# A four-stage transformer block in float32: in the last stage both normalisations go from VectorE to ScalarE, and the steps of a tile are spread over more turns

## The chip, the cores and the metric

The kernel runs on one core of a Trainium2 chip. The metric is the device time of one launch in microseconds. Every time below comes from the profile of one execution of the kernel before, or from its timed runs.

The engines are TensorE (PE in the rows; PEld is its weight load), VectorE (DVE), ScalarE (ACT), GpSimd (POOL) and SyncE (SP), which here issues all DMAs.

## The reference

The input x is 4 x 2048 rows of 512 numbers. Cut to what matters:

```python
x1 = x + attention(layernorm(x)) @ Wo            # 16 heads
x2 = (x1 - mean(x1)) / sqrt(var(x1) + 1e-5)
y = x2 + sigmoid(x2 @ gate_w + gate_b) * broadcast
out = x1 + (y - mean(y)) * rsqrt(var(y) + 1e-6) * out_gamma + out_beta
```

`broadcast` is one row of 512 per batch, computed by a small feed-forward network from the last row of that batch. The attention's scores, normalisations and everything else are in float32.

## The kernel before, in words

The program has four parts, one behind the other: `project` (first norm, q, k and v), `attend`, `think` (the small network, one row per batch) and `gate_all`, the last stage, which alone is changed. The last two are called from `conclude`.

`gate_all` works on 64 tiles of 128 rows by 512 columns. Rows lie on the 128 partitions. The stage loads four tiles at a time (a chunk, two buffers) and does everything else tile by tile. Products that need float32 accuracy are three matmuls on a high and a low part. For tile m the steps are:

- PE `project` (L1604): 12 matmuls give attention @ Wo in `ps_y`
- DVE `first` (L1513, L1515): x1 = ps_y + x, then its statistics; `moments(0)` (L1522) aggregates them to mean and variance
- POOL `invert(0)` (L1468, L1471): variance + eps, then the power -0.5, one number per partition
- DVE `normalise` (L1529): x2, by subtracting the mean and multiplying
- PE `turn` (L1614): four transposes of x2 into `ps_t`; ACT `high` (L1582) and DVE `low` (L1535) split the result into two parts
- PE `gates` (L1622, L1625): the bias and 12 matmuls into `ps_g`; ACT `sigmoid` (L1589)
- POOL `gate_bc` (L1488): gate times broadcast, into `gated`
- DVE `add_x2` (L1543, L1545): adds x2 to `gated`, then the statistics; `moments(1)` (L1522); POOL `invert(1)` (L1468, L1471)
- DVE `normalise2` (L1553) into `normed`; POOL `scale` (L1493): times gamma
- POOL `add_beta` (L1480): x1_beta = x1 + beta; DVE `add_up` (L1565): result = normed + x1_beta; SP stores it (L1439)

The order is written out by hand. Every engine runs turns, one per tile, and in turn t each step works on tile t minus its lag. `stages` is the list of (lag, step) of one engine, and its order in the list is the order within a turn. On DVE:

```python
TURN, GATE, NORM, OUT = 1, 2, 3, 4
stages = ((0, first), (TURN, low), (NORM, add_x2), (0, moments(0)), (OUT, add_up), (NORM, moments(1)),
          (0, normalise), (NORM, normalise2))
```

On POOL a turn is invert(0) of tile t, invert(1) of t-3, add_beta of t-1, scale of t-3, gate_bc of t-2. On PE it is project of t, turn of t-1, gates of t-2. Turns 0 to 7 and 56 to 63 are written out, turns 8 to 55 run in a hardware loop (`Fori`) of eight turns a pass, and `rest` adds the last turns for the steps with a lag.

Engines meet only through semaphores. An engine takes its instructions in order, so that a wait holds everything behind it. Buffers turn by tile number: x1, x2, x1_beta and result have four, gate, gated and normed two, each PSUM tensor two.

Of the kernel before, what the change touches and what calls it, by code (L numbers as in the profile page):

```python
# [11 lines left out]
P = 128  # L12
# [7 lines left out]
RT = CH // P  # L20
# [1314 lines left out]
def gate_all(nc, x, att_scr, gate_b, out_gamma, out_beta, out, wg_hi, wg_lo, ident, bc_scr, attT, x_in, loaded):  # L1335
# [10 lines left out]
    TURN, GATE, NORM, OUT = 1, 2, 3, 4  # L1346
    with ctx:  # L1347
# [6 lines left out]
        x1_beta = sb("x1_beta", [P, 4, D])  # L1354
        x2 = sb("x2", [P, 4, D])
# [3 lines left out]
        gated = sb("gated4", [P, 2, D])  # L1359
        normed = sb("normed4", [P, 2, D])  # L1360
# [5 lines left out]
        minus_half = sb("minus_half4", [P, 1])  # L1366
# [11 lines left out]
        eps_ready = [sem(f"eps_ready4{w}") for w in range(2)]  # L1378
        rstd_ready = [sem(f"rstd_ready4{w}") for w in range(2)]
# [11 lines left out]
        def staged(stages):  # L1391

            def body(i):
                for r in range(R):
                    for lag, stage in stages:
                        if positive(R * i + r - lag + 1):
                            stage(i + (r - lag) // R, (r - lag) % R)
            return body

        def rest(stages):  # L1400
            for late in range(max(lag for lag, _ in stages)):
                for lag, stage in stages:
                    if lag > late:
                        r = R + late - lag
                        stage(N - 1 + r // R, r % R)

        @block.sync
        def _(sp):
# [3 lines left out]
            def load(i, r):  # L1412

                if r % RT or (is_last(i, N) and r == RT):
                    return
                i, par = i + (r // RT + 1) // 2, (r // RT + 1) % 2
                n = 2 * i + par
                if positive(RT * (n - 1)):
                    sp.wait_ge(x1_ready, RT * (n - 1))
                load_chunk(sp, n, par, x, att_scr, attT, x_in, loaded)  # L1420

            def load_bc(i, r):

                if r % RT or (is_last(i, N) and r == RT):
                    return
                load_bc_chunk(i + (r // RT + 1) // 2, (r // RT + 1) % 2)

            def load_bc_chunk(i, par):
# [12 lines left out]

            load_bc_chunk(0, 0)
            stages = ((0, load), (OUT, store), (GATE, load_bc))
            peeled(sp, staged(stages), N)
            rest(stages)
# [4 lines left out]
        def _(pool):  # L1450
            pool.memset(minus_half[:, :], -0.5).then_inc(const_ready, 1)
            for w, value in enumerate((LN_EPS, FFN_EPS)):
                pool.memset(eps[:, w:w + 1], value).then_inc(const_ready, 1)
            pool.memset(pick[:, :].bitcast(F32), 0.0).then_inc(const_ready, 1)
            pool.wait_ge(const_ready, 4)
            for row in (0, 32):
                pool.memset(pick[row:row + 1, :].bitcast(F32), 1.0).then_inc(const_ready, 1)
            pool.wait_ge(const_ready, 6)
            pool.wait_ge(vec_loaded, 48)

            def invert(w):
                def stage(i, r):
                    m, v = R * i + r, r % 4
                    pool.wait_ge(mom_ready[w], m + 1)
                    if positive(m - 3):

                        pool.wait_ge((x2_ready, normed_ready)[w], m - 3)
                    pool.tensor_tensor(eps_var[:, v, w:w + 1], mom[:, v, w, 1:2], eps[:, w:w + 1], ALU.add)\  # L1468
                        .then_inc(eps_ready[w], 1)
                    pool.wait_ge(eps_ready[w], m + 1)  # L1470
                    pool.tensor_tensor(rstd[:, v, w:w + 1], eps_var[:, v, w:w + 1], minus_half[:, :], ALU.pow)\  # L1471
                        .then_inc(rstd_ready[w], 1)
                return stage

            def add_beta(i, r):
                m, v = R * i + r, r % 4
                pool.wait_ge(x1_ready, m + 1)
                if positive(m - 3):
                    pool.wait_ge(result_ready, m - 3)
                pool.tensor_tensor(x1_beta[:, v], x1[:, v], beta[:, :], ALU.add).then_inc(x1_beta_ready, 1)  # L1480

            def gate_bc(i, r):
                m, u = R * i + r, r % 2
                pool.wait_ge(bc_loaded[r // RT], 16 * (i + 1))
                pool.wait_ge(gate_ready, m + 1)
                if positive(m - 1):
                    pool.wait_ge(normed_ready, m - 1)
                pool.tensor_tensor(gated[:, u], gate[:, u], bc_in[:, r // RT], ALU.mult).then_inc(gated_ready, 1)  # L1488

            def scale(i, r):  # L1490
                m, u = R * i + r, r % 2
                pool.wait_ge(normed_ready, m + 1)
                pool.tensor_tensor(normed[:, u], normed[:, u], gamma[:, :], ALU.mult).then_inc(scaled_ready, 1)  # L1493

            stages = ((0, invert(0)), (NORM, invert(1)), (TURN, add_beta), (NORM, scale), (GATE, gate_bc))
            peeled(pool, staged(stages), N)
            rest(stages)

        @block.vector
        def _(dve):  # L1500
# [5 lines left out]
            def first(i, r):  # L1506
# [163 lines left out]
```

## Time and profile before

| | us |
|---|---|
| Median of 3 runs | 3818.44 |
| Lowest and highest run | 3817.66 and 3819.26 |
| Span of the profiled execution | 3820.3 |
| PE busy (share of the span) | 3539.2 (93%) |
| DVE busy | 2430.6 (64%) |
| POOL busy | 1943.8 (51%) |
| ACT busy | 1417.1 (37%) |

The profiled execution has no time of its own beside its span; the span, from the first to the last instruction, is 1.9 us above the median of the runs. The last stage takes about the final 550 us of it: its first x1 is made at 3286.1 us, its last result at 3817.1. The profile inspects one execution, gives each instruction a start and a duration, and says for idle time which instruction ended it. Matmuls overlap, so that PE's busy time is not a measure of how full PE is; the time from start to start is.

### The profile page before, as it was taken

How to read it: one execution, taken by the hardware profiler on the slowest of the kernel's cores; microseconds unless marked ns; L12 is line 12 of the kernel's file. 1: busy time of each engine (PE TensorE's matmuls, PEld its weight loads, DVE VectorE, ACT ScalarE, POOL GpSimd, SP SyncE). 2: the span in 40 equal slices, each digit the busy share in tenths (PEclk: the TensorE clock that was granted, in tenths of full speed). 3: DMA queues.
4: the chain of work that ended last, by engine and by line, in shares of the span. 5: the costliest groups of instructions: out<-in, count | busy, mean ns of one | idle time of the engine just before them, and what ended most of it. 6: DMA issues, size and time to landing. Idle time of an engine off the chain costs nothing. (4 is left out here: it accounts for less than half of the span.)

```text
span 3820.3 us, 62157 instructions
## 1 busy us (share of the span) xinstructions
PE 3539.2 (93%) x20716; PEld 2075.5 (54%) x20716; DVE 2430.6 (64%) x4220; ACT 1417.1 (37%) x1873; POOL 1943.8 (51%) x1276
## 2 busy tenths in 40 slices
PE   8999997999999999999999999999999984778876
PEld 6888884444554445454455545545555431466664
DVE  4333335777777677677677766767767733477776
ACT  2222221445444444444444544444444450111111
POOL 0000004466566565565656656556565660377776
PEclk9999997999999999999999999999999997899999
DMA  4554544131322313123122131322313104333442
GB/s 174 190 182 169 187 181 112 46 76 32 78 55 71 74 33 84 43 74 73 46 70 66 52 74 46 79 51 58 73 46 79 35 12 172 107 131 135 139 140 72
DMA packets 213045, 345.31 MB, mean 90 GB/s; under 512 B 19828, under 2 KB 56692, under 8 KB 212264
## 3 DMA queue, kind: packets, MB, share of 16 engines
q1 hardware_dynamic: 212776, 341.76, 30.3%
q8 instruction: 165, 2.70, 0.3%
q14 instruction: 104, 0.85, 0.1%
HBM read 205.37 MB, written 134.23 MB: 89 GB/s over the span
## 5 line engine op out<-in xcount | busy, mean ns | idle before, releaser
L800 DVE TENSOR_REDUCE maxima<-ps_side 128x1 f32<-128x512 f32 (+3 forms) x2560 | 1462.0, 601 | 528.0 <-PE ps_side L985 322.7
L750 POOL TENSOR_TENSOR probs<-probs 128x2048 f32<-128x2048 f32 (+1 forms) x320 | 1181.9, 3694 | 877.7 <-PE ps_top L1031 877.7
L896 ACT ACTIVATE probs<-ps_scores 128x1024 f32<-128x1024 f32 (+3 forms) x1280 | 1097.9, 894 | 1223.8 <-PE ps_scores L964 617.9
L985 PE MATMUL ps_side<-k_stack,q_stack 96*128 96x512 f32 (+3 forms) x2560 | 972.0, 428 | 26.1 <-DMA k_stack<-qk_scr 12.5
L985 PEld LDWEIGHTS ps_side<-k_stack,q_stack 96*128 96x128 f32 x2560 | 464.0, 192 | 693.3 <-DVE maxima L800 524.1
L964 PE MATMUL ps_scores<-q_stack,k_stack 98*128 98x512 f32 (+3 forms) x2560 | 792.0, 400 | 31.4 <-issue 28.6
L1031 PE MATMUL ps_top<-probs,v_in 128*32 128x512 f32 (+3 forms) x5120 | 601.5, 542 | 0.0
L964 PEld LDWEIGHTS ps_scores<-q_stack,k_stack 98*128 98x128 f32 x2560 | 477.5, 196 | 130.1 <-issue 59.7
L1045 PE MATMUL ps_bottom<-probs,ones 128*32 128x512 f32 (+1 forms) x2560 | 314.2, 563 | 1.7 <-POOL probs L750 1.7
L147 POOL TENSOR_TENSOR var_eps<-moments,eps 128x4 f32<-128x4 f32 x16 | 3.2, 201 | 498.7 <-DVE moments L166 498.7
L988 PE MATMUL ps_side<-mask_qk,ident_b 128*128 128x128 bf16 x1024 | 238.6, 234 | 0.0
L860 DVE RECIPROCAL inverse<-bottom 128x128 f32<-128x128 f32 x256 | 232.7, 926 | 0.6
L967 PE MATMUL ps_scores<-mask_kq,ident_b 128*128 128x128 bf16 x1024 | 232.8, 234 | 0.0
L287 PE MATMUL ps_mm<-xT_hi,w_hi 128*128 128x512 f32 x512 | 203.4, 397 | 5.0 <-DVE w_lo L197 5.0
L287 PE MATMUL ps_mm<-xT_hi,w_lo 128*128 128x512 f32 x512 | 200.7, 392 | 0.0
L287 PE MATMUL ps_mm<-xT_lo,w_hi 128*128 128x512 f32 x512 | 200.6, 392 | 0.0
L161 DVE BATCH_NORM_STATS2 stats<-x_in 128x6 f32<-128x512 f32 x64 | 39.6, 681 | 236.3 <-DMA x_in<-in_L_attn_x 236.3
L1604 PE MATMUL ps_y<-wg_hi,attT 128*128 128x512 f32 x512 | 169.3, 392 | 11.4 <-DVE bias_rows L1503 11.4
L243 ACT ACTIVATE qk_out<-ps_mm 128x512 fp32r<-128x512 f32 x128 | 76.6, 599 | 273.3 <-PE ps_mm L287 273.3
L1031 PEld LDWEIGHTS ps_top<-probs,v_in 128*32 128x32 f32 x5120 | 100.9, 108 | 127.4 <-issue 86.6
L185 DVE TENSOR_TENSOR qk_out<-ps_mm,qk_out 128x512 fp32r<-128x512 f32 x128 | 85.9, 687 | 121.6 <-ACT qk_out L243 119.6
L988 PEld LDWEIGHTS ps_side<-mask_qk,ident_b 128*128 128x128 bf16 x1024 | 101.1, 99 | 106.4 <-issue 60.5
(161 smaller groups left out, 4037.8 us busy)
## 6 DMA issues: line engine op xcount, KB each, us to landing
qk_scr<-qk_out SPq DMA_DIRECT2D x128, 512.0 KB, 2.8
q_stack<-qk_scr SPq DMA_DIRECT2D x192, 256.0 KB, 4.2
k_stack<-qk_scr SPq DMA_DIRECT2D x192, 256.0 KB, 6.1
x_in<-in_L_attn_x SPq DMA_DIRECT2D x32, 1024.0 KB, 10.7
att_scr<-att_out SPq DMA_DIRECT2D x64, 512.0 KB, 2.8
attT<-att_scr SPq DMA_DIRECT2D x32, 1024.0 KB, 8.7
v_scr<-v_out SPq DMA_DIRECT2D x64, 256.0 KB, 2.0
v_in<-v_scr SPq DMA_DIRECT2D x16, 1024.0 KB, 10.6
```

What stands on the lines that cost most here:

```text
L287: last = nc.tensor.matmul(ps_mm[:, k % BANKS], lhsT, rhs, start=(c == 0 and t == 0), stop=(c == KC - 1 and t == 2))
L750: pool.tensor_tensor(probs[:, one, :, w0:CH], probs[:, one, :, w0:CH], probs[:, other, :, w0:CH], ALU.add).then_inc(pair_summed, 1)
L800: nc.vector.tensor_reduce(maxima[:, u.step % TC, h, tb, sc + 1:sc + 2], ps_side[:, u.bank, 0:width], AX.X, ALU.max).then_inc(side_read, 1)
L860: nc.vector.reciprocal(inverse[:, cols], bottom[:, cols]).then_inc(inverse_ready, 1)
L896: nc.scalar.activation(probs[:, probs_buffer(ls, j), 2 * pair:2 * pair + 2, w0:CH], ps_scores[:, pair, :, w0:CH], ACT.Exp, scale=SCALE).th ...
L964: last = nc.tensor.matmul(ps_scores[:, pair, k, w0:CH], k_stack[0:STACK, par, h, j * P:(j + 1) * P], q_stack[0:STACK, c, h, w0:CH], start= ...
L967: last = nc.tensor.matmul(ps_scores[:, pair, k, w0:w0 + P], ident_b[:, :], mask_kq[:, :], start=False, stop=True)
L985: last = nc.tensor.matmul(ps_side[:, u.bank, 0:width], q_stack[0:QK_ROWS, c, h, tb * P:(tb + 1) * P], k_stack[0:QK_ROWS, par, h, sc * CH:s ...
L988: last = nc.tensor.matmul(ps_side[:, u.bank, width - P:width], ident_b[:, :], mask_qk[:, :], start=False, stop=True)
L1031: last = nc.tensor.matmul(ps_top[rows, w0:CH], v_in[:, par, j, rows], probs[:, probs_buffer(ls, j), h, w0:CH], start=(j == 0), stop=(j == ...
L1045: last = nc.tensor.matmul(ps_bottom[rows, w0:CH], ones[:, 0:DH], probs[:, probs_buffer(ls, j), h, w0:CH], start=(k == 0), stop=(k == STEP_ ...
L1604: last = nc.tensor.matmul(ps_y[:, r % 2], attT[:, par, a, c, (r % RT) * P:(r % RT + 1) * P], w[:, 0, c], start=(c == 0 and t == 0), stop=( ...
```

## The change

Both normalisations go to ScalarE, as an activation Identity with a scale (rstd) and a bias (shift = -mean x rstd) per partition. GpSimd makes these for two tiles at once: in turn t, `invert` handles the first norm of tile t and the second norm of tile t-5, in four instructions on two elements (times -1, plus eps, power, product).

The lags are new: normalise 1 (on ACT), turn, high and low 1, gates 2, sigmoid and gate_bc 4, add_x2 and its statistics 5, normalise2 and scale 6, add_up and store 7. add_beta is at lag 0. `one(i, r)` is an engine's turn, written in the order of the engine's instructions; `live` leaves out tiles that do not exist and `back` gives the indices of an earlier tile. x2 and x1_beta get eight buffers, gated and normed four. Now 16 turns are written out ahead of the loop, which runs turns 16 to 55, and seven turns follow the last.

```diff
-    TURN, GATE, NORM, OUT = 1, 2, 3, 4
+    NORM, TURN, GATES, BLEND, SUM, NORM2, OUT = 1, 2, 3, 4, 5, 6, 7
...
-        x1_beta = sb("x1_beta", [P, 4, D])
-        x2 = sb("x2", [P, 4, D])
+        x1_beta = sb("x1_beta", [P, 8, D])
+        x2 = sb("x2", [P, 8, D])
...
-        gated = sb("gated4", [P, 2, D])
-        normed = sb("normed4", [P, 2, D])
+        gated = sb("gated4", [P, 4, D])
+        normed = sb("normed4", [P, 4, D])
...
+            def one(i, r):
+                if r == 0 and live(i, r, 0):
+                    load(i, 1)
+                if r == RT and live(i, r, 0) and not is_last(i, N):
+                    load(i + 1, 0)
+                if live(i, r, OUT):
+                    store(*back(i, r, OUT))
+                if r % RT == 0 and live(i, r, 0):
+                    load_bc(i, r // RT)
...
+            def invert(i, r):
+
+                t, v = R * i + r, r % 4
+                ws = slice(0 if live(i, r, 0) else 1, 2 if live(i, r, SUM) else 1)
+                if live(i, r, 0):
+                    pool.wait_ge(mom_ready[0], t + 1)
+                if live(i, r, SUM):
+                    pool.wait_ge(mom_ready[1], t - SUM + 1)
...
+                pool.tensor_tensor(minus_mean[:, v, ws], mom[:, v, ws, 0], minus_one[:, ws], ALU.mult)
+                pool.tensor_tensor(eps_var[:, v, ws], mom[:, v, ws, 1], eps[:, ws], ALU.add).then_inc(eps_ready, 1)
+                pool.wait_ge(eps_ready, t + 1)
+                pool.tensor_tensor(rstd[:, v, ws], eps_var[:, v, ws], minus_half[:, ws], ALU.pow).then_inc(rstd_ready, 1)
+                pool.wait_ge(rstd_ready, t + 1)
+                pool.tensor_tensor(shift[:, v, ws], minus_mean[:, v, ws], rstd[:, v, ws], ALU.mult).then_inc(shift_ready, 1)
...
+            def one(i, r):
+                if live(i, r, BLEND):
+                    gate_bc(*back(i, r, BLEND))
+                if live(i, r, NORM2):
+                    scale(*back(i, r, NORM2))
+                if live(i, r, 0):
+                    add_beta(i, r)
+                if live(i, r, 0) or live(i, r, SUM):
+                    invert(i, r)
...
-            def normalise(i, r):
-                m, v = R * i + r, r % 4
-                dve.wait_ge(mom_ready[0], m + 1)
-                dve.wait_ge(rstd_ready[0], m + 1)
-                nc.vector.tensor_scalar(x2[:, v], x1[:, v], mom[:, v, 0, 0:1], rstd[:, v, 0:1], ALU.subtract, ALU.mult)\
-                    .then_inc(x2_ready, 1)
...
-                nc.vector.tensor_scalar(normed[:, u], gated[:, u], mom[:, v, 1, 0:1], rstd[:, v, 1:2],
-                                        ALU.subtract, ALU.mult).then_inc(normed_ready, 1)
...
-            stages = ((0, first), (TURN, low), (NORM, add_x2), (0, moments(0)), (OUT, add_up), (NORM, moments(1)),
-                      (0, normalise), (NORM, normalise2))
...
+            def one(i, r):
+                if live(i, r, OUT):
+                    add_up(*back(i, r, OUT))
+                if live(i, r, 0):
+                    first(i, r)
+                    moments_due(0, i, r, 0)
+                if live(i, r, SUM):
+                    add_x2(*back(i, r, SUM))
+                if live(i, r, 0):
+                    moments(0, i, r)
+                if live(i, r, SUM):
+                    moments_due(1, i, r, SUM)
+                if live(i, r, TURN):
+                    low(*back(i, r, TURN))
+                if live(i, r, SUM):
+                    moments(1, i, r)
...
+            def normalise(i, r):
+                m, v = R * i + r, r % 4
+                act.wait_ge(shift_ready, m + 1)
+                if positive(m - 7):
+                    act.wait_ge(sum_ready, m - 7)
+                    act.wait_ge(turned, m - 7)
+                nc.scalar.activation(x2[:, r], x1[:, v], ACT.Identity, bias=shift[:, v, 0:1], scale=rstd[:, v, 0:1])\
+                    .then_inc(x2_ready, 1)
...
+            def normalise2(i, r):
+
+                m, v, at = R * i + r, r % 4, (r + SUM) % 4
+                act.wait_ge(shift_ready, m + SUM + 1)
+                if positive(m - 3):
+                    act.wait_ge(result_ready, m - 3)
+                nc.scalar.activation(normed[:, v], gated[:, v], ACT.Identity, bias=shift[:, at, 1:2], scale=rstd[:, at, 1:2])\
+                    .then_inc(normed_ready, 1)
...
+            def one(i, r):
+                if live(i, r, BLEND):
+                    sigmoid(*back(i, r, BLEND))
+                if live(i, r, NORM2):
+                    normalise2(*back(i, r, NORM2))
+                if live(i, r, NORM):
+                    normalise(*back(i, r, NORM))
+                if live(i, r, TURN):
+                    high(*back(i, r, TURN))
...
+            def one(i, r):
+                if live(i, r, 0):
+                    project(i, r)
+                if live(i, r, TURN):
+                    turn(*back(i, r, TURN))
+                if live(i, r, GATES):
+                    gates(*back(i, r, GATES))
```

The order of instructions on three engines shows it. On VectorE, in the loop of the stage, one turn from x1 on, before:

```order
L1513 TENSOR_TENSOR x<-ps_y,x_in 128x512 [waits x1_beta_ready4,y_ready4]
L1515 BN_STATS stats<-x 128x6 [waits x1_ready4]
L1535 TENSOR_TENSOR x2T_lo<-ps_t,x2T_hi 128x512 [waits hi_ready4]
L1543 TENSOR_TENSOR gated<-gated,x 128x512 [waits gated_ready4,rstd_ready40,stats_ready40]
L1545 BN_STATS stats<-gated 128x6 [waits sum_ready4]
L1522 BN_AGGR mom<-stats 128x2
L1565 TENSOR_TENSOR result<-normed,x_beta 128x512 [waits x1_beta_ready4,scaled_ready4,stored42,rstd_ready41,stats_ready41]
L1522 BN_AGGR mom<-stats 128x2
L1529 TENSOR_SCALAR x<-x,mom,rstd 128x512 [waits rstd_ready40,mom_ready40]
L1553 TENSOR_SCALAR normed<-gated,mom,rstd 128x512 [waits result_ready4,rstd_ready41,mom_ready41]
```

and now:

```order
L1533 TENSOR_TENSOR x<-ps_y,x_in 128x512 [waits x2_ready4,x1_beta_ready4,y_ready4]
L1535 BN_STATS stats<-x 128x6 [waits x1_ready4]
L1558 TENSOR_TENSOR gated<-gated,x 128x512 [waits gated_ready4,x2_ready4,shift_ready4,stats_ready40]
L1560 BN_STATS stats<-gated 128x6 [waits sum_ready4]
L1545 BN_AGGR mom<-stats 128x2
L1552 TENSOR_TENSOR x2T_lo<-ps_t,x2T_hi 128x512 [waits hi_ready4,g_ready4,shift_ready4,stats_ready41]
L1545 BN_AGGR mom<-stats 128x2
L1567 ISA [waits x1_beta_ready4,scaled_ready4]
L1568 TENSOR_TENSOR result<-normed,x_beta 128x512 [waits stored40]
```

The last row of the second piece belongs to the next turn already (the ISA row only waits). Both normalisations (TENSOR_SCALAR) are gone, `result` has moved from the middle to the start of the turn, and x2T_lo stands behind add_x2 (`gated<-gated,x`) and ahead of the second aggregate.

On GpSimd, in the same loop, one turn before:

```order
L1468 TENSOR_TENSOR eps_var<-mom,eps 128x1 [waits x2_ready4,mom_ready40]
L1471 TENSOR_TENSOR rstd<-eps_var,minus_half 128x1 [waits eps_ready40]
L1468 TENSOR_TENSOR eps_var<-mom,eps 128x1 [waits normed_ready4,mom_ready41]
L1471 TENSOR_TENSOR rstd<-eps_var,minus_half 128x1 [waits eps_ready41]
L1480 TENSOR_TENSOR x_beta<-x,beta 128x512 [waits result_ready4,x1_ready4]
L1493 TENSOR_TENSOR normed<-normed,gamma 128x512 [waits normed_ready4]
L1488 TENSOR_TENSOR gated<-gate,bc_in 128x512 [waits normed_ready4,gate_ready4,bc_loaded40]
```

and now:

```order
L1499 TENSOR_TENSOR gated<-gate,bc_in 128x512 [waits normed_ready4,gate_ready4,bc_loaded41]
L1504 TENSOR_TENSOR normed<-normed,gamma 128x512 [waits normed_ready4]
L1491 TENSOR_TENSOR x_beta<-x,beta 128x512 [waits result_ready4,x1_ready4]
L1479 TENSOR_TENSOR minus_mean<-mom,minus_one 128x2 [waits x2_ready4,normed_ready4,mom_ready41,mom_ready40]
L1480 TENSOR_TENSOR eps_var<-mom,eps 128x2
L1482 TENSOR_TENSOR rstd<-eps_var,minus_half 128x2 [waits eps_ready4]
L1484 TENSOR_TENSOR shift<-minus_mean,rstd 128x2 [waits rstd_ready4]
```

The two pairs of eps and pow have become one block of four tiny instructions with one pow, and its first one waits for the aggregates of both norms (`mom_ready40`, `mom_ready41`). `gated` (gate_bc) is now the first large one, ahead of scale and beta add.

On ScalarE one turn has four activations, where it had sigmoid and x2T_hi:

```order
L1615 ACTIVATE gate<-ps_g 128x512 [waits gated_ready4,g_ready4]
L1623 ACTIVATE normed<-gated,shift,rstd 128x512 [waits result_ready4,shift_ready4]
L1600 ACTIVATE x<-x,shift,rstd 128x512 [waits turned4,sum_ready4,shift_ready4]
L1608 ACTIVATE x2T_hi<-ps_t 128x512 [waits g_ready4,turned4]
```

The second normalisation (of tile t-6) stands ahead of the first one (of tile t-1), and both wait for the same `shift_ready` count.

## Rows read from the trace of the kernel before

**Rows 1.** Windows: us, then busy PE, PEld, DVE, ACT, POOL; clock, DMA, GB/s

```profile
650.00:3050.00 2400.00, 2353.59 (x15171) 1195.29 (x15170) 1727.96 (x3005) 1113.37 (x1396) 1436.20 (x696) 0.99 0.24 60
3315.00:3788.00 473.00, 378.93 (x1685) 297.81 (x1684) 352.87 (x581) 69.46 (x116) 343.98 (x407) 0.98 0.38 127
```

**Rows 2.** Waits from 3315 to 3788: engine and tile, waited for, us in total, times, longest

```profile
PE ps_t L1614 <- DVE x L1529: 93.9, 55, 1.9
```

**Rows 3.** Timeline of VectorE: start, duration, engine, line, operation, idle before

```profile
3318.13 0.69 DVE L1543 TENSOR_TENSOR gated<-gated,x 128x512 f32<-128x512 f32 x1 [0.74 <-POOL gated L1488]
3318.85 0.69 DVE L1545 BATCH_NORM_STATS2 stats<-gated 128x6 f32<-128x512 f32 x1
3319.46 0.16 DVE L1522 BATCH_NORM_AGGREGATE mom<-stats 128x2 f32<-128x6 f32 x1
3319.55 0.66 DVE L1565 TENSOR_TENSOR result<-normed,x_beta 128x512 f32<-128x512 f32 x1
...
3320.99 0.55 DVE L1529 TENSOR_SCALAR x<-x,mom,rstd 128x512 f32<-128x512 f32 x1 [0.69 <-POOL rstd L1471]
3322.03 1.46 DVE L1553 TENSOR_SCALAR normed<-gated,mom,rstd 128x512 f32<-128x512 f32 x1 [0.50 <-POOL rstd L1471]
...
3326.15 0.69 DVE L1543 TENSOR_TENSOR gated<-gated,x 128x512 f32<-128x512 f32 x1 [0.74 <-POOL gated L1488]
```

**Rows 4.** Timeline of GpSimd in the same turn

```profile
3319.71 0.55 POOL L1468 TENSOR_TENSOR eps_var<-mom,eps 128x1 f32<-128x1 f32 x1 [1.61 <-DVE mom L1522]
3320.33 0.55 POOL L1471 TENSOR_TENSOR rstd<-eps_var,minus_half 128x1 f32<-128x1 f32 x1
3320.85 0.19 POOL L1468 TENSOR_TENSOR eps_var<-mom,eps 128x1 f32<-128x1 f32 x1
3321.12 0.82 POOL L1471 TENSOR_TENSOR rstd<-eps_var,minus_half 128x1 f32<-128x1 f32 x1
3321.91 1.29 POOL L1480 TENSOR_TENSOR x_beta<-x,beta 128x512 f32<-128x512 f32 x1
...
3324.82 1.29 POOL L1488 TENSOR_TENSOR gated<-gate,bc_in 128x512 f32<-128x512 f32 x1
```

**Rows 5.** Timeline of VectorE: x1 of tiles 3, 5 and 63

```profile
3300.54 0.69 DVE L1513 TENSOR_TENSOR x<-ps_y,x_in 128x512 f32<-128x512 f32 x1 [1.94 <-PE ps_y L1604]
...
3315.39 0.68 DVE L1513 TENSOR_TENSOR x<-ps_y,x_in 128x512 f32<-128x512 f32 x1
...
3788.04 0.68 DVE L1513 TENSOR_TENSOR x<-ps_y,x_in 128x512 f32<-128x512 f32 x1
```

**Rows 6.** Timeline of VectorE and GpSimd at tile 2

```profile
3292.43 1.28 POOL L1480 TENSOR_TENSOR x_beta<-x,beta 128x512 f32<-128x512 f32 x1
...
3292.59 1.41 DVE L1529 TENSOR_SCALAR x<-x,mom,rstd 128x512 f32<-128x512 f32 x1 [1.02 <-POOL rstd L1471]
```

**Rows 7.** Timeline of TensorE: a turn at full clock, and a drop

```profile
3501.01 0.66 PE L1614 MATMUL ps_t<-ident,x 128*128 128x128 f32 x4 [1.83 <-DVE x L1529]
...
3504.49 0.39 PE L1604 MATMUL ps_y<-wg_hi,attT 128*128 128x512 f32 x1
...
3506.98 0.39 PE L1604 MATMUL ps_y<-wg_hi,attT 128*128 128x512 f32 x1
...
3509.30 0.66 PE L1614 MATMUL ps_t<-ident,x 128*128 128x128 f32 x4 [1.93 <-DVE x L1529]
...
3510.72 0.63 PE L1625 MATMUL ps_g<-wg_hi,x2T_lo 128*128 128x512 f32 x1
3511.14 0.63 PE L1625 MATMUL ps_g<-wg_hi,x2T_hi 128*128 128x512 f32 x1
```

**Rows 8.** Groups by line and form over the whole run: count, busy us, mean ns

```profile
L896 ACT ACTIVATE probs<-ps_scores 128x1024 f32<-128x1024 f32 x896 | 880.9, 1022 | 722.7 <-PE ps_scores L964 617.9 <-PE ps_scores L967 103.7
...
L1575 ACT ACTIVATE bias_rows<-gate_bias 128x512 fp32r<-128x512 f32 x1 | 0.6, 630 | 16.1 <-DMA beta<-in_L_ffn_out_beta 16.1
...
L149 POOL TENSOR_TENSOR rstd<-var_eps,minus_half 128x4 f32<-128x4 f32 x16 | 16.2, 1011 | 1.3
```

More of the change, by code:

```diff
@@ L1365, in gate_all @@
         rstd = sb("rstd4", [P, 4, 2])
[L1366 removed]
+        shift = sb("shift4", [P, 4, 2])
+        minus_mean = sb("minus_mean4", [P, 4, 2])
+        minus_half = sb("minus_half4", [P, 2])
+        minus_one = sb("minus_one4", [P, 2])
         eps = sb("eps4", [P, 2])
@@ L1389, in gate_all, with back, live, turns @@
         out_rows = out.rearrange("b (r p) d -> p (b r) d", p=P)
-        def staged(stages):
+        def back(i, r, lag):
+            return i + (r - lag) // R, (r - lag) % R
+        def live(i, r, lag):
+            return not isinstance(i, int) or 0 <= R * i + r - lag < TILES
+        def turns(eng, one):
             def body(i):
                 for r in range(R):
[L1395 to L1405, printed above, removed]
+                    one(i, r)
+            body(0)
+            body(1)
+            with eng.Fori(2, N - 1) as i:
+                body(i)
+            body(N - 1)
+            for r in range(OUT):
+                one(N, r)
         @block.sync
@@ L1410, in _, with load @@
                 sp.dma_start(dst[:, :], vec.partition_broadcast(P)).then_inc(vec_loaded, 16)
[L1412 to L1416, printed above, removed]
+            def load(i, par):
                 n = 2 * i + par
@@ L1440, in store @@
                     .then_inc(stored[r % 4], 16)
[L1442 to L1445, printed above, removed]
+            def one(i, r):
[7 more added lines that the diff above has]
+                    load_bc(i, r // RT)
+            turns(sp, one)
             for s in stored:
@@ L1490, in scale @@
+                pool.tensor_tensor(gated[:, r % 4], gate[:, r % 2], bc_in[:, r // RT], ALU.mult).then_inc(gated_ready, 1)
             def scale(i, r):
-                m, u = R * i + r, r % 2
+                m, v = R * i + r, r % 4
                 pool.wait_ge(normed_ready, m + 1)
-                pool.tensor_tensor(normed[:, u], normed[:, u], gamma[:, :], ALU.mult).then_inc(scaled_ready, 1)
-            stages = ((0, invert(0)), (NORM, invert(1)), (TURN, add_beta), (NORM, scale), (GATE, gate_bc))
@@ L1499, in _ @@
+            turns(pool, one)
         @block.vector
@@ L1626, in gates @@
                 last.then_inc(g_ready, 1)
+            def one(i, r):
[5 more added lines that the diff above has]
+                    gates(*back(i, r, GATES))
             pe.wait_ge(bias_ready, 1)
-            pe.wait_ge(const_ready, 6)
-            stages = ((0, project), (TURN, turn), (GATE, gates))
-            peeled(pe, staged(stages), N)
-            rest(stages)
+            pe.wait_ge(const_ready, 7)
+            turns(pe, one)
 def build(nc, x, Wq, Wk, Wv, Wo, in_gamma, in_beta, agg_w, agg_b, pn_gamma, pn_beta, d1_w, d1_b, d2_w, d2_b,
```

100 lines of the change are left out of this document (38 added, 62 removed).

## Prediction

> **What bounds the kernel now.** I read the windows first: from 3315 to 3788 us TensorE (PE) is busy 379 of 473 us, VectorE (DVE) 353, GpSimd (POOL) 344, ScalarE (ACT) 69, DMA 0.38 [rows 1]. Nothing is full, so a loop of waits must set the pace. The waits say who idles: in 55 of those 58 turns PE waits for x2 [rows 2], so PE follows. Then the timeline of one turn shows the loop [rows 3, 4]. From `gated` (add_x2) at 3318.13: 0.72 to its statistics, 0.61 to the aggregate, POOL's eps and pow for both norms until 3321.94, the second normalisation 3322.03 to 3323.49, POOL's scale and gate_bc until 3326.11, and the next add_x2 at 3326.15. That is 8.02 us, alternating between DVE and POOL, with no PE in it. Over 58 turns, from tile 5 to tile 63, x1 comes every (3788.04 - 3315.39)/58 = 8.15 us [rows 5]; the 0.13 over 8.02 is register waits inside the hardware loop. PE's own work is less: transposes to the first projection matmul 3.48 us, first projection matmul to the last one 2.49, and 0.23 more to the next instruction: 6.20 us [rows 7].
>
> Two things happen inside the turn. A one-element eps takes 0.19 us when alone and 0.55 when it starts under DVE's `result` add, ending just behind it [rows 3, 4]. The second normalisation takes 1.46 us beside POOL's beta add; early on, the first one takes 1.41 us beside such an add that began 0.16 us sooner, against 0.55 alone [rows 3, 4, 6]. So DVE and POOL exclude each other in some pairs of instructions, and whoever comes second ends behind the first.
>
> **The change part by part.**
> *Normalisations off DVE.* Per tile 0.55 + 1.46 us leave DVE. They stood on the loop above. DVE keeps six 512-wide instructions and two aggregates: 6 x about 0.7 + 0.2, some 4.4 us, below PE.
> *ACT gets them.* Four 512-wide activations are 4 x 0.6 = 2.4 us of a turn, so ACT is no bound. For the form with scale and bias per partition no row exists. The nearest is a 512-wide copy from SBUF at 0.63; a 1024-wide one at 1.02 is the upper end, and 0.63 itself the lower, since it is the same width and source with fewer operands [rows 8]. I take 0.63. The Trainium skill, "ScalarE: Activation LUTs", section "What ACT_TABLE_LOAD costs", says each [128,1] pointer operand adds about 93 ns, so two would give about 0.8 us; no row here shows it, and the sum would then end some 10 us later. The instruction order shows as many table loads as before (3), so no switching per tile.
> *POOL.* Two pows become one on two elements: one element is 0.55, four are 1.01 [rows 4, 8], so I take 0.70. Three tiny instructions stay beside it at about 0.19 each, where there were two. POOL's turn is 3 x 1.26 + 0.70 + 3 x 0.19 + gaps, some 5.3 us plus what DVE locks out. A little below PE.
> *Lags and buffers.* The old loop is gone: add_x2 uses a `gated` that POOL wrote one turn earlier, and scale is a turn behind its normalisation. SP moves stores to seven turns back; each waits for `result`, made at the start of the same DVE turn, and the next load behind it waits for an x1 that is made later anyway. With DMA at 0.38, I cost loads and stores at nothing; their cover is four tiles of lookahead, over 25 us.
>
> *What is late next.* One new loop has no slack; it spans two tiles. Projection of t, x1(t), then on DVE in order statistics, add_x2(t-5), statistics, aggregate, low(t-1), second aggregate; only then may POOL invert both norms; then ACT runs norm2(t-5) ahead of norm(t); then PE transposes t, runs gates(t-1) and starts the projection of t+2. Its terms:
> - projection, first start to last end: 2.88 [rows 7]
> - handover: 0.10 (pow ends 3320.88, x2 starts 3320.99) [rows 3, 4]
> - DVE: x1, statistics and add_x2 at 0.72 each, each waiting for the one before; statistics to aggregate 0.61, aggregate to low 0.09, low to the second aggregate 0.61: 3.47 [rows 3]
> - POOL from the aggregate's start: `result` of the next turn goes ahead and locks out the first tiny one until 0.80 (3319.46 to 3320.26, as now); eps 0.19, gap 0.07, pow 0.70, gap 0.08, shift 0.19, handover 0.10: 2.13 [rows 3, 4, 8]
> - two activations: 1.26; handover 0.10
> - transposes to the next projection: 3.48 [rows 7]
>
> Sum 13.42, with 0.15 for register waits 13.57, halved **6.79 us per tile**.
>
> *The lock on add_x2.* add_x2 reads two SBUF tensors, as `result` does, and a DVE instruction can be the one locked out [rows 6]. It asks at 2.98 + 1.44 = 4.42 us after the projection's start. POOL's shift ends at 2.98 + 3.47 + 2.03 - 6.79 = 1.69; gate_bc, scale and beta add then start at about 1.7, 2.95 and 4.2. So the request falls on the seam between scale and the beta add. If the beta add is first, add_x2 ends at 5.5 + 0.55 rather than 5.1 and the turn lengthens by half the 1 us. That pushes POOL's block later in the next turn, and add_x2 then gets in ahead. It corrects itself, at 0.05 to 0.15 per tile. I take 0.1: **6.9 us**.
>
> This is where a page bears on it. The rows [rows 3, 4] show POOL locked out by a two-input DVE add, and never the reverse: in all turns add_x2 comes after POOL's block. The Trainium skill, "SBUF — State Buffer", section "Who interferes with whom", says a DVE instruction with two SBUF inputs contends with a GpSimd one that reads SBUF, and who issues first keeps the port for its whole length. By that rule the reverse happens too, which is the first rival below; without it the sum is 6.79, 6 us less in all.
>
> *Ends of the stage.* Filling: turns 4 and 5 run at PE's pace, since add_x2 and what follows it only begin in turn 5, so x1(5) comes at 3300.54 + 2 x 6.2 = 3312.9 instead of 3315.39 [rows 5]: -2.5. Draining: seven turns at POOL's pace, after x1(63): 5.6 to that turn's shift, 5.4, three times 4.4 (gate_bc, scale, invert under the lock) and 3.9 for five more, then 5.3 for normalising, scaling, adding and storing tile 63, as estimates from the durations above: 33.4, against 3820.3 - 3788.0 = 32.3 now: +1.1.
>
> *Total.* 58 x (8.15 - 6.9) = 72.5, plus 1.4: 73.9 off the span of 3820.3, so 3746.4. The median of the runs is 1.9 below that span: **3744 us**. The forecast's own range is 6.6 to 7.2 per tile, 3727 to 3762.
>
> **The rivals.**
> *Add_x2 loses every time.* If POOL's back-to-back instructions leave DVE no gap, it waits for scale and beta add both, ends at the beta add's end + 0.55, and the delay feeds back: it settles at 2.0 us, 7.8 per tile, 3797 us. For it: the next POOL instruction starts with the end of the one before, 3321.91 behind 3321.94 [rows 4]. Against it: a locked-out DVE instruction ended 0.29 after POOL's (3293.71 to 3294.00) [rows 6], so it was ready at once, while a POOL instruction does not take the port at its start: pow locked out until 3321.54 still needed 0.40 of its 0.55 [rows 3, 4], so DVE has some 0.15 us to slip in.
> *PE becomes the bound.* If the two-tile loop is shorter than summed by 1.2 us (two activations overlapping, less lockout), the pace is PE's 6.2: 58 x 1.95 + 1.4 = 114.5 less, 3704 us. For it: the loop is within 10% of it.
> *The same.* A wait that I priced at nothing (a lock on both DVE adds together with slow activations near 1.0) restores 8.15 per tile: 3817 us. It would need 2.5 us per two tiles beyond the forecast.
> *Slower: PE's clock.* Today PE's time is hidden, so a drop of its clock costs nothing. After the change PE is on the loop. In the level of 1.2 GHz a gate matmul takes 0.63 instead of 0.39, 0.43 from start to start, and a tile's PE work grows from 6.2 to about 11.7 us [rows 7]. Before the drop at 3510 PE had been idle for 1.9 us [rows 7]. The kernel becomes slower if the low level holds in more than (8.28 - 6.2)/5.5 = 38% of the stage; at half of it the pace is 8.95 and the time 3863 us. Against it: the mean granted clock is 0.98 in this stage now and 0.99 in attention, where PE is busy 98% [rows 1]; with shorter idle gaps drops should be rarer.
>
> **How the numbers follow.** Forecast 0.62; add_x2 loses (7.3 to 7.8 per tile) 0.17; PE bound 0.10; the same 0.04; slower 0.07, the clock and what I did not see. The range 3706 to 3792 leaves out the last two and the outer edge of the rivals beside it, together under 0.2. About 0.2% (7.6 us) is what a measurement of this kernel can tell from no change: faster 0.89, same 0.04, slower 0.07.
>
> **What would show it.** x1 every 6.9 us; DVE busy about 4.4 us of a turn; PE's gap before the transposes about 0.7 us, released by ACT's x2; the new activations near 0.63; pow on two elements near 0.7; POOL's first tiny instruction still stretched by `result`; some add_x2 longer than 0.69. Wrong: gaps before PE over 1.2 us, add_x2 at 1.2 us or more as a rule (first rival), no gap at all (second), or a granted clock under 0.8.

## The result, and the profile after

The changed kernel takes 3697.57 us (median of 4 runs, 3693.02 to 3702.47) against 3818.85: the ratio is 0.9685, with a 95% interval of 0.9673 to 0.9697. It is 121 us faster. Forecast were 3744 us and a range of 3706 to 3792, so the direction was right and the size was not: the time lies below the range, near the rival in which PE becomes the bound (3704).

The profiled execution is the longest of the four: its time is 3702.47 us, its span 3700.7. First the window of the stage's steady part (length, busy us of PE, PEld, DVE, ACT, POOL, then PE's clock, DMA share, GB/s), to hold against [rows 1]:

```profile
3315.00:3660.00 345.00, 345.00 (x1630) 285.33 (x1629) 286.04 (x449) 145.55 (x224) 327.37 (x393) 1.00 0.49 172
```

PE is busy in all 345 of 345 us at full clock, where it was busy in 379 of 473. POOL stands at 327 (95%), DVE at 286 (83%). The waits from 3320 to 3660 (engine and tile, waited for, total, times, longest):

```profile
ACT normed L1623 <- POOL shift L1484: 141.5, 55, 3.1
ACT gate L1615 <- PE ps_g L1668: 53.6, 55, 1.5
DVE x L1533 <- PE ps_y L1647: 35.6, 40, 1.2
```

There is no row in which PE waits, against 93.9 us over 55 turns in [rows 2]. ScalarE and VectorE wait for others, which costs nothing. The pace is read from x1 of tiles 5 and 63, as in [rows 5]:

```profile
3309.10 0.69 DVE L1533 TENSOR_TENSOR x<-ps_y,x_in 128x512 f32<-128x512 f32 x1 [3.93 <-PE ps_y L1647]
...
3665.80 0.69 DVE L1533 TENSOR_TENSOR x<-ps_y,x_in 128x512 f32<-128x512 f32 x1 [1.02 <-issue]
```

(3665.80 - 3309.10)/58 = 6.15 us per tile, where it was 8.15. One PE turn (TensorE's timeline), to hold against [rows 7]:

```profile
3505.64 0.60 PE L1657 MATMUL ps_t<-ident,x 128*128 128x128 f32 x4
3505.99 0.48 PE L1665 MATMUL ps_g<-bias_rows,pick 128*128 128x512 f32 x1
3506.31 0.39 PE L1668 MATMUL ps_g<-wg_hi,x2T_hi 128*128 128x512 f32 x1
...
3509.06 0.39 PE L1647 MATMUL ps_y<-wg_hi,attT 128*128 128x512 f32 x1
...
3511.78 0.60 PE L1657 MATMUL ps_t<-ident,x 128*128 128x128 f32 x4
```

From transposes to transposes 6.14 us: 0.35 for the transposes, 0.32 from the bias matmul to the next one, 2.75 for the gates and 2.72 for the projection, with each instruction starting as the one before lets go.

The 119.6 us between the two spans divide as follows. The 58 steady tiles gave 472.65 - 356.70 = 116.0. The filling, from x1 of tile 0 to that of tile 5, gave 8.3 (29.3 before, 21.0 now). The drain behind x1(63) took 2.6 back (32.3 before, 34.9 now), and the stage began 2.0 later.

Now DVE, POOL and ACT in the changed kernel's turn, where the lock between DVE and POOL can be read in both directions:

```profile
3500.75 0.80 ACT L1600 ACTIVATE x<-x,shift,rstd 128x512 f32<-128x512 f32 x1
...
3501.14 0.69 DVE L1558 TENSOR_TENSOR gated<-gated,x 128x512 f32<-128x512 f32 x1
3501.24 1.74 POOL L1504 TENSOR_TENSOR normed<-normed,gamma 128x512 f32<-128x512 f32 x1
...
3502.95 1.28 POOL L1491 TENSOR_TENSOR x_beta<-x,beta 128x512 f32<-128x512 f32 x1
3503.29 1.50 DVE L1568 TENSOR_TENSOR result<-normed,x_beta 128x512 f32<-128x512 f32 x1
...
3504.19 0.65 POOL L1479 TENSOR_TENSOR minus_mean<-mom,minus_one 128x2 f32<-128x2 f32 x1
...
3507.25 1.30 POOL L1504 TENSOR_TENSOR normed<-normed,gamma 128x512 f32<-128x512 f32 x1
3507.30 1.80 DVE L1558 TENSOR_TENSOR gated<-gated,x 128x512 f32<-128x512 f32 x1
```

At 3501.14 VectorE's add_x2 (`gated<-gated,x`) starts first and takes 0.69; POOL's scale, 0.10 later, takes 1.74 in place of 1.30 and ends 1.15 behind add_x2. In the next turn scale starts first, at 3507.25, by 0.05, and takes 1.30; now add_x2 takes 1.80 and ends 0.55 behind it. At 3503.29 `result` is locked out by the beta add (3502.95 to 3504.23) and takes 1.50. Before the change POOL had locked out only the normalisations; all of VectorE's two-input adds in the steady part took 0.66 to 0.70.

Three groups of the steady part (line, engine, operation, count, busy us, mean ns of one, idle before):

```profile
L1568 DVE TENSOR_TENSOR result<-normed,x_beta 128x512 f32<-128x512 f32 x56 | 72.0, 1286 | 0.0
...
L1623 ACT ACTIVATE normed<-gated,shift,rstd 128x512 f32<-128x512 f32 x56 | 45.8, 817 | 143.3 <-POOL shift L1484 143.3
...
L1482 POOL TENSOR_TENSOR rstd<-eps_var,minus_half 128x2 f32<-128x2 f32 x56 | 39.4, 704 | 4.4
```

The new activation takes 817 ns, the pow on two elements 704, and `result`, 660 to 690 when alone, 1286 on average.

### The profile page after: what moved, and what is told of

It reads as the page before. It is cut to its first block and busy times, and to the rows that moved or that the text cites. A ratio compares the mean times of both kernels' runs of the same rounds, so it can differ in the third digit from the quotient of the medians.

```text
span 3700.7 us, 62308 instructions
## 1 busy us (share of the span) xinstructions
PE 3520.1 (95%) x20716; PEld 2075.0 (56%) x20716; DVE 2363.9 (64%) x4092; ACT 1507.0 (41%) x2001; POOL 1943.1 (53%) x1297
```

## The experiments

The first question is why the two-tile loop, summed at 6.79 us and forecast at 6.9 with the lock, did not hold the pace. In the changed kernel, x2 is made by ScalarE at 3500.75 to 3501.55 and its transposes start at 3505.64: it lies there for 4.1 us. The diff has the answer: `NORM, TURN, GATES, ... = 1, 2, 3, ...`. The transposes and both splits (`turn`, `high`, `low`) are two turns behind x1 and the gates three. The section on the change says one and two, which is wrong, and the loop was summed for that order.

**e1_lag1: the order that was summed.**

```diff
-    NORM, TURN, GATES, BLEND, SUM, NORM2, OUT = 1, 2, 3, 4, 5, 6, 7
+    NORM, TURN, GATES, BLEND, SUM, NORM2, OUT = 1, 1, 2, 4, 5, 6, 7
```

> The changed kernel with the transposes one turn after x1 and the gates two turns (TURN, GATES = 1, 2 in place of 2, 3), all else as changed: the order for which the prediction's two-tile loop was summed. If that sum is sound and only the lag was misread, the loop from projection to transposes now spans two tiles: 13.57 us plus 2 x 0.18 for the activations as measured (0.81 in place of 0.63), halved 6.97, with 0.1 for the lock 7.05 per tile in place of 6.15; PE idle 0.9 us ahead of the transposes in every turn; about 58 x 0.9 = 52 us more than the changed kernel, near 3750. Rival, the terms of the sum are too large: PE stays busy without a gap, 6.15 per tile, within 5 us of the changed kernel.

Measured: 3758.62 us (3757.58 to 3761.49), 61 above the changed kernel, and (3720.66 - 3308.61)/58 = 7.10 us per tile. Its timeline:

```profile
3500.71 0.65 PE L1657 MATMUL ps_t<-ident,x 128*128 128x128 f32 x4 [1.51 <-ACT x L1600]
3501.01 1.42 DVE L1558 TENSOR_TENSOR gated<-gated,x 128x512 f32<-128x512 f32 x1 [0.19 <-DVE stats L1535]
...
3504.38 0.39 POOL L1479 TENSOR_TENSOR minus_mean<-mom,minus_one 128x2 f32<-128x2 f32 x1 [0.80 <-DVE mom L1545]
...
3506.01 0.82 ACT L1623 ACTIVATE normed<-gated,shift,rstd 128x512 f32<-128x512 f32 x1 [3.45 <-POOL shift L1484]
...
3506.74 0.80 ACT L1600 ACTIVATE x<-x,shift,rstd 128x512 f32<-128x512 f32 x1
...
3507.59 0.66 PE L1657 MATMUL ps_t<-ident,x 128*128 128x128 f32 x4 [0.52 <-ACT x L1600]
```

From VectorE's add_x2 at 3501.01 over its aggregate, POOL's block at 3504.38 and ScalarE's two activations to the transposes at 3507.59, each step follows the one before: PE stood still for 0.52 us there, and for 1.51 ahead of the transposes of the turn before. The sum stands, 7.05 expected and 7.10 measured, though not each of its terms: add_x2 takes 1.25 us on average, 0.56 more than alone, where 0.2 was allowed for the lock in a loop, and the two activations with their handover, which overlap, take 1.58 instead of 1.72. With a lag of one the loop sets the pace; the lag of two takes it off the path. In the traces 55 us are the pace and 5 the filling.

**e2_no_bias: how near is the next bound?** The gate's bias is left out of the computation.

```diff
-                nc.tensor.matmul(ps_g[:, u], pick[:, :], bias_rows[:, :], start=True, stop=False)
...
-                        last = nc.tensor.matmul(ps_g[:, u], xT[:, u, c], w[:, 1, c], start=False, stop=(c == KC - 1 and t == 2))
+                        last = nc.tensor.matmul(ps_g[:, u], xT[:, u, c], w[:, 1, c], start=(c == 0 and t == 0), stop=(c == KC - 1 and t == 2))
```

> The changed kernel without the bias matmul of the gate (the gate's bias is left out of the computation). If PE alone is the bound of the last stage, each tile is shorter by the 0.32 us from that matmul to the next: 5.83 per tile, 64 x 0.32 = 20 us less than the changed kernel. Rival, POOL (busy 95% of the steady part) is as much the bound: the pace stops at 6.0 or above, under 10 us less, and PE shows gaps.

Measured: 3692.62 us (3690.83 to 3696.46), 5 less than the changed kernel. The two ranges overlap, so the pace decides: (3659.03 - 3308.93)/58 = 6.04 per tile. The rival holds, except that PE's gaps hardly show (it is busy 343.5 of 345 us). GpSimd's timeline through one turn:

```profile
3503.01 1.30 POOL L1499 TENSOR_TENSOR gated<-gate,bc_in 128x512 f32<-128x512 f32 x1
3504.26 1.75 POOL L1504 TENSOR_TENSOR normed<-normed,gamma 128x512 f32<-128x512 f32 x1
3505.97 1.29 POOL L1491 TENSOR_TENSOR x_beta<-x,beta 128x512 f32<-128x512 f32 x1
3507.21 0.64 POOL L1479 TENSOR_TENSOR minus_mean<-mom,minus_one 128x2 f32<-128x2 f32 x1
...
3509.02 1.30 POOL L1499 TENSOR_TENSOR gated<-gate,bc_in 128x512 f32<-128x512 f32 x1
```

then VectorE's locked instructions and x2T_lo, with the first gate product on PE:

```profile
3503.15 1.70 DVE L1558 TENSOR_TENSOR gated<-gated,x 128x512 f32<-128x512 f32 x1
...
3505.61 0.69 DVE L1552 TENSOR_TENSOR x2T_lo<-ps_t,x2T_hi 128x512 fp32r<-128x512 f32 x1
...
3506.31 1.49 DVE L1568 TENSOR_TENSOR result<-normed,x_beta 128x512 f32<-128x512 f32 x1
3506.36 0.50 PE L1667 MATMUL ps_g<-wg_hi,x2T_hi 128*128 128x512 f32 x1
```

POOL goes from gate_bc at 3503.01 to gate_bc at 3509.02 without a gap beyond its own handovers: 6.01 us, of which scale and the first tiny instruction (0.64) were stretched by VectorE. VectorE's two adds take 1.70 and 1.49. The first gate product starts 0.06 behind the end of VectorE's x2T_lo, which it needs: PE follows.

VectorE has no gap in this turn either. What tells the two apart are the turns written out ahead of the loop, where PE is not held up and x1 comes every 5.92 us. There POOL already takes 6.02 from gate_bc to gate_bc (3339.12, 3345.14, 3351.16), without a gap, while VectorE idles 0.54 and 0.44 us ahead of x1. POOL falls behind by 0.1 a tile until the others wait for it. So PE's 6.15 is a bound with only 0.1 to 0.15 us of room behind it: POOL, with what VectorE locks out, is next.

The same turns show that the bias matmul was priced too high. The 0.32 us is what the first matmul behind the transposes takes; without the bias that is a gate product (3344.57 to 3344.89), and only 0.23 falls away. PE alone would have given 5.92 per tile and some 15 us, not 5.83 and 20.

**e3_two_pows: the one block for two norms undone.**

```diff
+                for w in todo:
+                    n = t + 1 - (SUM if w else 0)
+                    pool.tensor_tensor(minus_mean[:, v, w:w + 1], mom[:, v, w, 0:1], minus_one[:, w:w + 1], ALU.mult)
+                    pool.tensor_tensor(eps_var[:, v, w:w + 1], mom[:, v, w, 1:2], eps[:, w:w + 1], ALU.add).then_inc(eps_ready[w], 1)
...
```

> The changed kernel with GpSimd's norms made one after the other again: four one-element instructions for each norm in place of four two-element ones for both; lags, buffers and ScalarE as changed. If POOL is next to the bound (5.9 us of a 6.15 us turn), the added 2 x 0.55 - 0.70 + 3 x 0.19 + gaps = 1.1 to 1.2 us make it the bound: 6.8 to 7.1 per tile, 38 to 55 us more than the changed kernel. Rival, POOL's busy time is mostly waiting for VectorE's locks and shrinks to make room: 6.15 to 6.4, under 15 us more.

Measured: 3752.49 us (3749.44 to 3754.22), 55 above, (3713.97 - 3309.33)/58 = 6.98 per tile. From 3330 to 3640 POOL is busy 294 of 310 us and PE 286. The waits of that stretch:

```profile
DVE x2T_lo L1559 <- ACT x2T_hi L1615: 90.5, 44, 2.5
...
PE ps_g L1672 <- DVE x2T_lo L1559: 23.1, 38, 1.0
```

PE now waits for the low half of x2's transposes, VectorE for the high half, and ScalarE makes that behind its two normalisations, which wait for POOL's shift (205 us in 45 turns). POOL itself has no gap from gate_bc to gate_bc (3499.04 to 3506.09, 7.05 us). The block for two norms is needed: without it POOL is the bound.

**e4_norms_on_dve: the lags and the block without ScalarE.**

```diff
-                nc.scalar.activation(x2[:, r], x1[:, v], ACT.Identity, bias=shift[:, v, 0:1], scale=rstd[:, v, 0:1])\
+                nc.vector.tensor_scalar(x2[:, r], x1[:, v], rstd[:, v, 0:1], shift[:, v, 0:1], ALU.mult, ALU.add)\
...
-                nc.scalar.activation(normed[:, v], gated[:, v], ACT.Identity, bias=shift[:, at, 1:2], scale=rstd[:, at, 1:2])\
+                nc.vector.tensor_scalar(normed[:, v], gated[:, v], rstd[:, at, 1:2], shift[:, at, 1:2], ALU.mult, ALU.add)\
```

> The changed kernel with both normalisations back on VectorE (as multiply and add with the same scale and shift), lags, buffers and the one pow as changed: the new lags without the move to ScalarE. If the move is needed, VectorE carries 5.2 us of a turn now plus 0.55 and up to 1.45 (locked out by POOL): 7.2 or more per tile, 60 us or more above the changed kernel, near 3760. Rival, the lags alone bring the gain: 6.15 to 6.4 per tile, under 15 us more.

Measured: 3759.73 us (3755.92 to 3763.10), 62 above, (3714.43 - 3302.90)/58 = 7.10 per tile. VectorE's timeline, from one `result` to the next:

```profile
3500.13 0.66 DVE L1568 TENSOR_TENSOR result<-normed,x_beta 128x512 f32<-128x512 f32 x1
...
3502.31 1.28 DVE L1583 TENSOR_SCALAR normed<-gated,rstd,shift 128x512 f32<-128x512 f32 x1 [0.20 <-DVE stats L1535]
3503.51 0.53 DVE L1575 TENSOR_SCALAR x<-x,rstd,shift 128x512 f32<-128x512 f32 x1
3503.97 1.78 DVE L1558 TENSOR_TENSOR gated<-gated,x 128x512 f32<-128x512 f32 x1
...
3507.30 0.66 DVE L1568 TENSOR_TENSOR result<-normed,x_beta 128x512 f32<-128x512 f32 x1
```

VectorE is busy 297 of 310 us, with the second normalisation locked out to 1.28 and add_x2 to 1.78. It is the bound. The move to ScalarE is needed too. The run puts both normalisations between x1's statistics and add_x2; another place in the turn might lose less to the lock and was not run.

**e5_act_old_lags: ScalarE alone.** The kernel before with only its normalisations on ScalarE; GpSimd makes a shift for each norm.

```diff
+                    pool.tensor_tensor(minus_mean[:, v, w:w + 1], mom[:, v, w, 0:1], minus_one[:, :], ALU.mult)
...
+                    pool.tensor_tensor(shift[:, v, w:w + 1], minus_mean[:, v, w:w + 1], rstd[:, v, w:w + 1], ALU.mult)\
+                        .then_inc(shift_ready[w], 1)
...
-            stages = ((TURN, high), (GATE, sigmoid))
+            stages = ((TURN, high), (0, normalise), (NORM, normalise2), (GATE, sigmoid))
```

> The kernel before with only its two normalisations moved to ScalarE (same lags, same buffers, one pow per norm, each norm's four tiny instructions on GpSimd). If the lags carry the gain, the old loop stays closed: from add_x2, 0.72 + 0.61 to the aggregate, POOL's two norms now 3.1 in place of 2.5, beta add 1.29 (ScalarE's 0.81 hides beside it), scale and gate_bc 2.54, handover 0.04: 8.3 plus 0.13 of register waits, 8.4 per tile, some 15 us slower than the kernel before. Rival, VectorE's normalisation was what the loop paid for: 1.46 - 0.81 less, 7.5 per tile, near 3780.

Measured: 3831.19 us (3828.16 to 3832.42) against 3819.54 for the kernel before, timed beside it: ratio 1.0031, interval 1.0019 to 1.0043, so 0.3% slower, little but clear of noise. The pace is (3789.70 - 3306.84)/58 = 8.33. Its timeline shows the old loop, still closed:

```profile
3500.33 1.29 POOL L1489 TENSOR_TENSOR x_beta<-x,beta 128x512 f32<-128x512 f32 x1
3500.41 0.82 ACT L1601 ACTIVATE normed<-gated,shift,rstd 128x512 f32<-128x512 f32 x1 [0.36 <-POOL shift L1480]
...
3501.57 1.28 POOL L1502 TENSOR_TENSOR normed<-normed,gamma 128x512 f32<-128x512 f32 x1
...
3502.81 1.27 POOL L1497 TENSOR_TENSOR gated<-gate,bc_in 128x512 f32<-128x512 f32 x1
...
3504.29 0.69 DVE L1549 TENSOR_TENSOR gated<-gated,x 128x512 f32<-128x512 f32 x1 [1.36 <-POOL gated L1497]
...
3505.62 0.17 DVE L1534 BATCH_NORM_AGGREGATE mom<-stats 128x2 f32<-128x6 f32 x1
...
3508.73 1.29 POOL L1489 TENSOR_TENSOR x_beta<-x,beta 128x512 f32<-128x512 f32 x1
```

From beta add to beta add 8.40 us: scale, gate_bc, add_x2 at 3504.29, its aggregate at 3505.62, and POOL's two norms until 3508.7. ScalarE's activation at 3500.41 lies beside the beta add and costs nothing, but POOL's four extra tiny instructions lie on the loop. PE's granted clock is lower here than in any other of these runs, 0.91 from 3315 to 3660 against 0.97 before the change. That does not explain the time: PE is not on this loop, and while the clock goes from 0.88 to 0.96 POOL's beta adds come every 8.26 to 8.49 us throughout the hardware loop.

**after_again, e6_early and e7_early_drain: what is left at the two ends.** The stage's filling and drain are no part of the steady pace. PE's first two projection matmuls in the changed kernel, then in e6_early:

```profile
3282.70 0.79 PE L1647 MATMUL ps_y<-wg_hi,attT 128*128 128x512 f32 x1 [10.00 <-DVE bias_rows L1522]
3283.29 0.63 PE L1647 MATMUL ps_y<-wg_lo,attT 128*128 128x512 f32 x1
```

```profile
3274.23 0.47 PE L1650 MATMUL ps_y<-wg_hi,attT 128*128 128x512 f32 x1 [2.62 <-PEq L1117]
3274.53 0.40 PE L1650 MATMUL ps_y<-wg_lo,attT 128*128 128x512 f32 x1
```

The edit lets PE wait for the bias rows only ahead of the first gate product, and moves VectorE's share of them to turn 2:

```diff
+                if isinstance(m, int) and m == 0:
+                    pe.wait_ge(bias_ready, 1)
+                    pe.wait_ge(const_ready, 7)
                 pe.wait_ge(lo_ready, m + 1)
...
-            pe.wait_ge(bias_ready, 1)
-            pe.wait_ge(const_ready, 7)
             turns(pe, one)
...
+                if isinstance(i, int) and R * i + r == 2:
+                    bias_low()
```

> The changed kernel once more, on the chip of this call, as the reference for the next two: 3698 within 5 us by every theory.

> The changed kernel, in which PE no longer waits for the gate's bias rows before its first projection but only before its first gate product, and VectorE makes the low part of those rows in turn 2. In the changed kernel PE's first projection starts 7.4 us behind the stage's first DMA issue, released by those rows. If PE bounds the stage from its first matmul on, all of the wait comes off: 6 to 8 us less than the changed kernel. Rival, the second chunk's load (issued at the stage's start, 11 to 15 us to land) then holds the fifth tile: under 4 us less.

Measured: the changed kernel 3697.93 us (3696.93 to 3700.05), e6_early 3688.71 (3688.42 to 3693.30): 9 less. PE had been idle 10.00 us ahead of its first projection, released by VectorE's bias rows, and is now idle 2.62. The first theory holds, with two things that it did not count. After the idle 10 us the changed kernel's first projection runs at the lower clock level (1.2 GHz): 0.63 us a matmul where it is 0.40 in e6_early, a granted clock of 0.54 from 3282.7 to 3288.1 and then 1.00. In e6_early, after 2.62 us idle, it is 1.00 from the start. From PE's first matmul to x1(0) it takes 5.43 us in the one and 3.11 in the other. Against that, the filling from x1(0) to x1(5) is 1.6 longer. With the 7.4 us less of idle time that makes 7.4 + 2.3 - 1.6 = 8.1 us, of 9 between the medians.

The end of the changed kernel, where tile 60's turn and the last ones follow each other on POOL:

```profile
3688.15 1.26 POOL L1504 TENSOR_TENSOR normed<-normed,gamma 128x512 f32<-128x512 f32 x1
...
3689.51 0.67 POOL L1480 TENSOR_TENSOR eps_var<-mom,eps 128x1 f32<-128x1 f32 x1
...
3690.26 0.88 POOL L1482 TENSOR_TENSOR rstd<-eps_var,minus_half 128x1 f32<-128x1 f32 x1
...
3691.44 0.81 ACT L1623 ACTIVATE normed<-gated,shift,rstd 128x512 f32<-128x512 f32 x1 [3.62 <-POOL shift L1484]
```

gate_bc (not shown), scale and the tiny instructions follow each other on POOL, with eps and pow stretched to 0.67 and 0.88 by VectorE's adds, and ScalarE's activation at 3691.44 waits for them. e7_early_drain takes scale and ScalarE's activation out of those turns and puts two fused instructions on VectorE in place of them and of `result`:

```diff
+                nc.vector.scalar_tensor_tensor(normed[:, v], gated[:, v], mom[:, at, 1, 0:1], gamma[:, :],
+                                               ALU.subtract, ALU.mult).then_inc(normed_ready, 1)
...
+                nc.vector.scalar_tensor_tensor(result[:, v], normed[:, v], rstd[:, at, 1:2], x1_beta[:, r],
+                                               ALU.mult, ALU.add).then_inc(result_ready, 1)
```

> As e6_early, and in the seven turns behind the last tile the second normalisation, gamma and the last sum are two fused instructions on VectorE in place of one each on ScalarE, GpSimd and VectorE. If GpSimd sets the pace of the drain (4.4 us a turn: gate_bc, scale, invert under VectorE's lock), a turn without scale takes some 3.2 and the last tile saves one handover and 0.8: 7 to 11 us less than e6_early. Rival, the drain hangs on PE's last gates and the chain behind them: under 3 us less.

Measured: 3681.46 us (3678.74 to 3687.12), 7.3 less than e6_early. From x1(63) to the end of the span it is 3679.4 - 3651.7 = 27.7 us, where e6_early has 3691.5 - 3656.6 = 34.9: the gain lies in the drain. Late in the drain gate_bc now comes 3.58 and 3.24 us behind the one before, where e6_early has 4.48 and 4.45. With a ratio of 0.9641 to the kernel before (0.9628 to 0.9654), where the changed kernel timed beside it has 0.9681 (0.9668 to 0.9694), this version beats both.

## Why the prediction was wrong, point by point

| kernel | us per tile | median us |
|---|---|---|
| before | 8.15 | 3818.85 |
| ScalarE alone (e5) | 8.33 | 3831.19 |
| lags and block, normalisations on VectorE (e4) | 7.10 | 3759.73 |
| transposes and gates one turn nearer (e1) | 7.10 | 3758.62 |
| lags and ScalarE, two blocks (e3) | 6.98 | 3752.49 |
| the change | 6.15 | 3697.57 |
| the change without the bias matmul (e2) | 6.04 | 3692.62 |

**The step that failed** is "One new loop has no slack; it spans two tiles". It spans three. PE's turn t+2 is the projection of t+2, the transposes of t and the gates of t-1, so that what late transposes hold up is the projection of t+3. The same terms, with 0.18 more for each activation, sum to 13.9 us, which over three tiles is 4.6 per tile, under PE's 6.15 with much room. The trace bears this out: 13.9 us and the 4.1 for which x2 lies ready make 18.0, close to three turns of 6.15 (18.45). And e1, in which the loop does span two tiles, runs at 7.10. I had read the lags of the kernel before (TURN 1, GATE 2) into the new line of constants. With the right divisor, the prediction's own rows give 6.2 per tile from PE's turn, 58 x 1.95 + 1.4 and 3704 us, which was written down as a rival with a chance of 0.10; its argument, that the loop lies within 10% of PE, was wrong as well, since the loop lies far below. What is left between 3704 and the measured time is mainly the two ends, of which more below.

**What held.** The old loop between DVE and POOL, with no PE in it: e5 leaves it closed and pays for the extra POOL work. PE's turn: 6.20 from the rows, 6.15 measured. The loop's sum: 7.05 expected for the order that it describes, 7.10 measured in e1. The pow on two elements: 0.70 taken, 0.704 measured. POOL's first tiny instruction, stretched under `result`. Loads and stores at nothing: with 172 GB/s in place of 127, no engine waits for a DMA in the steady part.

**Busy time under the lock.** VectorE was put at 4.4 us of a turn and POOL at 5.3 plus what is locked out; they are busy 5.1 and 5.8, since each waits inside its own instructions. That left the changed kernel much nearer to its next bound than the prediction says.

**The activation.** I took 0.63 us, the copy's duration. It took 0.817. An estimate from the figures of the Trainium skill, "ScalarE: Activation LUTs", section "What ACT_TABLE_LOAD costs", is 0.8 for 512 elements with a scale and a bias as pointers, and the trace agrees: the page was right and the nearest row was not. In the changed kernel it cost nothing, since ScalarE is busy 146 of 345 us; in e1 it is on the loop.

**The lock.** The two-input adds on VectorE and POOL's instructions exclude each other in both directions: scale was stretched to 1.74 at 3501.24, add_x2 to 1.80 at 3507.30. The Trainium skill, "SBUF — State Buffer", section "Who interferes with whom", has this as its rule for a VectorE instruction with two SBUF inputs and a GpSimd one that reads SBUF, and the trace agrees. The first rival, add_x2 losing to scale and beta add both, did not happen: add_x2 takes 0.99 on average and at most 1.84, and in e1, where it takes 1.25, it loses to one instruction only. In e2 add_x2 asks at 3503.15 during gate_bc, ends 0.54 behind it at 3504.85, and the scale that starts at 3504.26 is the one that is stretched, to 1.75. A waiting VectorE instruction gets in between two POOL instructions, as the argument against that rival said.

**The clock.** PE was granted full speed over the whole steady part, 1.00 against 0.98, with PE never idle. The slower rival did not come about. The lower level was met where PE had been idle for long, in PE's first 5.4 us of the stage (see e6_early).

**The ends.** The drain was forecast at 33.4 us and took 34.9. The filling was forecast to gain 2.5 and gained 8.3: the later lags let PE run at its own pace from tile 3 on, and the first three x1 came 2.7 us apart.

## What to carry to other kernels

The pace of a loop of waits is its length divided by the number of tiles that it spans, so the lag constants of the changed code must be read before any duration; one turn of lag was worth as much here (0.95 us per tile) as moving two normalisations to another engine. Before trusting a sum, follow one tile through the order of each engine and count the turns.

Parts of a change need not add up. ScalarE alone (e5, with the tiny instructions that it needs) made the kernel slower. Of the second turn of lag, the block for two norms and the move to ScalarE, any one undone costs 55 to 62 us, because each undoing brings back a different bound near 7 us. The new lags without both of the others were not run.

Once an engine bounds the steady part, the two ends of the stage are what is left: a wait placed too early and a drain at another engine's pace gave 16 us here for small edits.

## What the runs showed of the hardware that was not expected

The lock between a two-input add on VectorE and GpSimd's elementwise instructions is decided by 0.1 us or less: at 3501.14, 0.10 ahead of POOL, VectorE wins and keeps 0.69; at 3507.30, 0.05 behind POOL, it loses and takes 1.80. VectorE's average of the steady part for `result` is 1286 ns where it takes 660 to 690 undisturbed. Both engines' busy times contain this waiting, so POOL's 95% in the changed kernel is not 95% of work; yet e2 shows that it does bound, with VectorE's 95% in the same run partly such waiting.
